# Layout of the first sequence's values moved ahead of one weight piece on GpSimd, and one weight piece moved behind four masks

## The edit

In the list of the head, `build.0` moves from behind `piece_rest.6` to the front, ahead of `piece_rest.5`. `piece_rest.6` moves from behind `piece_rest.5` to behind `window.3`, the mask of the fourth head. The copy of piece 6 on ScalarE (`split`) is no longer the last instruction before the head; it comes behind `square.0`, ahead of the copies of pieces 7 to 10. No instruction is added or removed.

```diff
         head_order = (
-            "score.0 piece_rest.5 up3.0 rest_turn.0 piece_rest.6 gate_rows.0 gate_rows.1 build.0 "
+            "score.0 build.0 piece_rest.5 up3.0 rest_turn.0 gate_rows.0 gate_rows.1 "
             "out_bias.0 log_rows.0 route_b.0 up1.0 build.1 gate.0 log_rows.1 plain.0 gate_rows.2 "
             "gate_rows.3 route_c.0 damp.0 rest_keep.0 window.0 damp.1 rest_store.0 damp.2 window.1 "
-            "correlate.0 count_rest.0 gate_rows.4 damp.3 route_d.0 window.2 square.0 window.3 log_rows.2 "
-            "split.7 split.8 correlate.1 piece_rest.7 split.9 route_e.0 score.1 split.10 piece_rest.8 "
+            "correlate.0 count_rest.0 gate_rows.4 damp.3 route_d.0 window.2 square.0 window.3 piece_rest.6 "
+            "log_rows.2 split.6 split.7 split.8 correlate.1 piece_rest.7 split.9 route_e.0 score.1 split.10 piece_rest.8 "
             "gates_turn.0 correlate.2 damp.4 correlate.3 silu.0 score.2 piece_rest.9 square.1 glu.0 up1.1 "
...
             gene_logs(1)
             expose(1)
-            split(6)
```

## What the kernel has to compute

```python
xn = layernorm(x)                                   # x: (8, 256, 128)
# attention, 16 heads of 8, m[i, j] = (j <= i) & (j >= i - 128)
g, v = heads(xn @ Wg.T + bg), heads(xn @ Wv.T + bv)
corr = (g_i . g_j) / (|g_i| |g_j| + 1e-8) * m
corr = (corr + 1) / 2
denom = mean_j(corr) + 0.5
fitness = 1 / (denom * sum_i(1 / denom))
attn = softmax(where(m, corr * fitness_i, -1e10))
a = (attn @ v) @ Wo.T + bo
# experts
weights, indices = top_k(softmax(xn @ Wr), 4)       # each expert takes its first C pairs only
y = sum over chosen e of weight_e * ((silu(xn @ W1[e]) * (xn @ W3[e])) @ W2[e])
z = (silu(xn @ Ws1) * (xn @ Ws3)) @ Ws2
x = x + a + y + z
```

## The kernel as it stood

| | |
|---|---|
| median of 3 runs | 328.7 us (327.95 to 330.79) |
| the profiled execution: its time, its span | 330.99 us, 329.1 us |
| busy, share of the span: PE, DVE, ACT, POOL | 88%, 84%, 78%, 70% |
| granted TensorE clock over the span | 0.951 |
| granted clock, 24 to 42 / 42 to 51 / 51 to 60 / 60 to 78 us | 0.79 / 0.69 / 0.60 / 0.91 |
| POOL busy in 42 to 51 / 51 to 60 us | 7.39 of 9.00 / 9.00 of 9.00 us |
| ACT busy in 42 to 51 / 51 to 60 us | 5.54 of 9.00 / 8.10 of 9.00 us |
| PE busy in 42 to 51 / 51 to 60 / 145 to 212 us | 6.89 of 9.00 / 7.80 of 9.00 / 65.63 of 67.00 us |

### Profiler output for the unedited kernel

How to read it: one execution, slowest core, us unless ns; L and a number is a source line. 1 busy time by engine, 2 the same in 40 slices (tenths; PEclk the granted TensorE clock), 3 DMA queues, 4 the chain that set the end, 5 groups by cost and what they waited for, 6 DMA issues and landing times.

```text
span 329.1 us, 8584 instructions
## 1 busy us (share of the span) xinstructions
PE 288.5 (88%) x2225; PEld 206.2 (63%) x2225; DVE 275.4 (84%) x537; ACT 255.4 (78%) x601; POOL 229.4 (70%) x384
## 2 busy tenths in 40 slices
PE   0476478979999999999999989999999899999973
PEld 0376345646676767577767766776677666767742
DVE  3899976797897988897979888979798889898982
ACT  2477959786996798789878978897789698968811
POOL 5305569995975985798759857976698588867720
PEclk9998775989999999999999999999999999999995
DMA  5928424574785466459865784559557556755100
GB/s 170 390 90 204 87 46 97 150 228 153 173 230 149 113 177 168 121 127 176 220 154 116 183 181 106 138 148 229 142 131 190 152 123 138 183 130 113 27 0 33
DMA packets 31368, 48.41 MB, mean 147 GB/s; under 512 B 4080, under 2 KB 11760, under 8 KB 31344
## 3 DMA queue, kind: packets, MB, share of 16 engines
q1 hardware_dynamic: 31344, 48.14, 58.3%
HBM read 44.58 MB, written 3.54 MB: 146 GB/s over the span
## 4 chain that ended last, share of the span: by engine, by line
PE 59%; DVE 20%; issue 7%; ACT 7%; POOL 3%; DMA 3%; SPq 0%; DVEq 0%; ACTq 0%; POOLq 0%
PE H L1357 9%; PE U L1295 9%; PE H L1359 7%; PE H L1358 7%; PE S L1272 5%; PE Y L1371 4%; PE Y L1373 3%; PE Y L1372 3%; PE TA L1309 2%; DMA row_log<-logs_dram 2%; DVE num L1087 2%; PE TB L1339 2%; DVE hidden_lo L1015 2%; DVE num L1091 2%; DVE num L1081 2%
## 5 line engine op out<-in xcount | busy, mean ns | idle before, releaser
L604 POOL TENSOR_TENSOR xT<-xT,up_stage 128x512 f32<-128x512 f32 x64 | 91.1, 1424 | 25.6 <-DVE xT L1047 22.2
L593 POOL TENSOR_SCALAR_AFFINE_SELECT damp<-damp 128x256 f32<-128x256 f32 x128 | 64.5, 504 | 32.8 <-ACT damp L737 32.7
L1026 DVE SCALAR_TENSOR_TENSOR corr<-damp,S 128x384 f32<-128x384 f32 x128 | 67.0, 548 | 14.4 <-POOL damp L595 8.0
L768 ACT ACTIVATE corr<-corr 128x384 f32<-128x384 f32 x128 | 65.7, 515 | 15.1 <-DVE corr L1026 15.0
L735 ACT ACTIVATE damp<-row_log,key_log 128x256 f32<-128x256 f32 x128 | 64.2, 501 | 6.4 <-issue 3.5
L1015 DVE TENSOR_TENSOR hidden_lo<-xT,hidden_hi 128x512 fp32r<-128x512 f32 x68 | 67.5, 993 | 1.0 <-ACT hidden_hi L759 0.8
L1357 PE MATMUL H<-x_hi,up_hi 128*128 (+1 forms) x136 | 63.1, 464 | 5.9 <-issue 2.5
L1047 DVE TENSOR_TENSOR xT<-xT,H 128x512 f32<-128x512 f32 x68 | 46.3, 681 | 10.6 <-PE H L1359 6.6
L1359 PE MATMUL H<-x_hi,up_lo 128*128 (+1 forms) x136 | 54.6, 401 | 0.0
L1358 PE MATMUL H<-x_lo,up_hi 128*128 (+1 forms) x136 | 54.4, 400 | 0.0
L737 ACT ACTIVATE damp<-row_log,key_log 128x128 f32<-128x128 f32 x128 | 50.3, 393 | 0.0
(11 more groups left out here) (184 smaller groups left out, 424.8 us busy)
## 6 DMA issues: line engine op xcount, KB each, us to landing
row_log<-logs_dram SPq DMA_DIRECT2D x32, 512.0 KB, 5.7
up_stage<-gates_dram SPq DMA_DIRECT2D x128, 128.0 KB, 4.4
key_query<-planes_dram SPq DMA_DIRECT2D x48, 128.0 KB, 3.6
planes_dram<-planes SPq DMA_DIRECT2D x4, 512.0 KB, 3.5
x<-tokens_in SPq DMA_DIRECT2D x4, 256.0 KB, 5.0
tokens_out<-x SPq DMA_DIRECT2D x4, 256.0 KB, 2.3
up_stage<-up_in SPq DMA_DIRECT2D x2, 384.0 KB, 7.1
corr<-up_in SPq DMA_DIRECT2D x2, 384.0 KB, 7.1
```

The costliest lines, as they stand in the source:

```text
L593: nc.gpsimd.affine_select(out=t[:, 0:3:2, :], in_=t[:, 0:3:2, :], compare_op=ALU.is_ge, fill=outside, base=0, pattern=[[0, 2], [1, P]], ch ...
L604: nc.gpsimd.tensor_tensor(hidden[hidden_slot[k]], hidden[hidden_slot[k]], gate_row[slot][:, :], ALU.mult).then_inc(gated_done.sem, 1)
L768: nc.scalar.activation(corr2[g % 2][:, h, :], corr[g % 2][:, h, :], ACT.Square, scale=0.5).then_inc(squared2.sem, 1)
L1026: nc.vector.scalar_tensor_tensor(out=corr[g % 2][:, h, :], in0=damp[k % T_RING][:, :, :].rearrange("p a b -> p (a b)"), scalar=1.0, in1=S[ ...
```

## Forecast, written ahead of the run

The loop is bound by TensorE and keeps its length; in the head GpSimd sets the pace, and its low parts end about 1.0 us earlier: 328.7 - 1.0 = 327.7 us, range 326.0 to 330.0 us.

## On the chip

Run time went down by 0.81%.

| | before | after |
|---|---|---|
| median of 20 runs | 329.12 us (326.92 to 332.80) | 326.48 us (324.63 to 331.54) |
| ratio, 95% interval | | 0.9919 (0.9895 to 0.9943) |
| profiled execution: time, span | 330.99, 329.1 us | 328.48, 326.4 us |
| granted TensorE clock over the span | 0.951 | 0.964 |

The change makes the kernel 0.8% faster, 2.7 us (0.0081 x 329), with an interval from 1.9 to 3.5 us. The forecast was 1.0 us. The ratio is taken from fast runs alone, which leaves out three of the changed kernel's 20, those over 1.5% above its fastest.

The account below looks back on a forecast made before the run.

Parts of the forecast that it names:

- the wait that the change removes: Head, ScalarE: with the layout no longer behind piece 6, the first decay tile can start at 42.0 instead of 46.16 us.
- The end of the routing: Head, VectorE: busy with the routing until 46.0 us, so the first product gains only the 1.87 us it idled.
- the prediction's own path, through GpSimd: Head, GpSimd: piece 7 starts near 49.8 instead of 50.76 us, so the chain of low parts ends about 1.0 us earlier.
- What the end follows: Head: ScalarE and VectorE are 1.6 to 1.8 us ahead, but GpSimd lets through only its smaller figure, about 1.0 us.
- The rival: Head: decay tiles start no earlier, piece 6's 1.83 us become pure delay, about 330.5 us; slower by over 1%: chance 0.08.

## Looking back

### Why the prediction had the direction right and the size wrong

**What made the kernel faster.** Moving piece 6 behind the four masks did. With that move alone, the layout left in its place, the kernel took 0.9910 of the time before (0.9874 to 0.9946), the whole gain; with the layout moved alone it took 0.9968 (0.9928 to 1.0007). GpSimd's work on piece 6 had held up two engines: VectorE, where one addition of the routing took 1.13 us longer beside the subtraction, and ScalarE, whose decay tiles waited for the layout behind it. The moments that follow are counted in each trace from the start of the routing's exponent on ScalarE, since the whole head shifts from one execution to the next. After the change the first decay tile starts 4.3 us earlier and the first product of scores and decay 3.0 us (on the span's own time, 44.48 us where it was 47.87). ScalarE's first square is 3.8 us earlier, its first Silu 3.05 us and TensorE's second expert pair, which needs that Silu, 2.76 us. In the 12 us behind the pair's start TensorE is busy 11.83 us before and 12.00 us after. The kernel became 2.7 us faster (ratio 0.9919, 0.9895 to 0.9943). One run ties the time to these moments: the changed kernel with one routing operation done twice on VectorE, which puts the routing's end and the first product back by 1.25 and 1.26 us and the Silu by 1.25, measured 0.9992 of the kernel before (0.9954 to 1.0030), that is, the gain was gone.

**The forecast and the outcome.** The measured 326.48 us lies in the predicted range of 326.0 to 330.0 us, near its lower edge, and the gain is 2.7 us where 1.0 us was forecast. The direction and the wait that the change removes were right; one term of the sum was too small.

**The wait that the change removes: right.** The prediction said that the first decay tile could start at 42.0 instead of 46.16 us, because its layout had to queue behind piece 6 on GpSimd. It started at 41.48. It also said that the low part of piece 5 would end 0.6 us later, unfelt by TensorE. It ended no later at all (38.53 us where it was 39.22), since the layout took 1.14 us instead of 1.6 and filled the time in which GpSimd had waited for ScalarE's copy. With the layout moved behind piece 5 again the ratio was 0.9910, the same within the interval.

**The end of the routing: the step that failed.** The prediction took VectorE as busy with the routing until 46.0 us and so gave the first product only the 1.87 us that VectorE had idled. But the routing was that long because of piece 6: one instruction took 1.75 us beside GpSimd's subtraction, ending 0.42 us after it, and 0.62 us with the subtraction gone. That is 1.13 us of the step; the rest came from the head starting 0.4 us earlier in this trace. The product gained 3.4 us, not 1.87. The same mis-sizing put the end of ScalarE's square, and with it the start of its copy of piece 6, at 47.1 (the copy started at 45.49) and the low part of piece 7 at 49.8 (it was 48.16). Counted from the exponent, GpSimd came to piece 7 2.2 us earlier (7.11 us against 9.31), not 1.0. So with this one term put right, the prediction's own path, through GpSimd, gives 2.2 us, which lies inside the measured 1.9 to 3.5 us.

**What the end follows: a step that looks wrong and isn't settled.** The prediction said that of two chains, GpSimd's low parts and the one through ScalarE and VectorE, the end would follow GpSimd's, which gained less. Two runs lean against that. With only the layout moved, GpSimd came to piece 7 nearly as early as after the change (7.36 against 7.11 us from the exponent, 9.31 before), but the kernel gained 1.1 us, not 2.7; what lagged were the first product (5.33 against 3.43 us) and the second expert pair (11.26 against 10.38). With piece 6's low part cut to 16 of 768 columns, GpSimd was another 1.2 to 1.6 us earlier and the ratio went only from 0.9919 to 0.9903. But the intervals are wide: the first run's leaves a gain of up to 2.4 us, and the second may be up to 1.8 us faster than the changed kernel. And with one routing operation done twice, the chain that ended last runs through GpSimd from 46.0 to 59.7 us. One line misled: the wait of TensorE's second expert pair, put down to GpSimd's low part. That pair needs no piece that was open; it needs the Silu, which had ended 0.14 us before.

**The rival: did not come true.** The prediction's way to the other side was that something else would hold the decay tiles, for about 330.5 us. Nothing did; ScalarE went from the routing's exponent straight to the first tile.

**The granted clock: its share isn't settled.** The profiled clocks are 0.951 before and 0.964 after, and TensorE's busy time fell from 288.5 to 286.2 us for the same 2,225 instructions, so in these two traces the clock goes with the gain. Among the runs with a clock of 0.971 or more the order of the kernels stays: the mean span is 325.8 us for three of the kernel before, 325.6 us for three with the routing operation done twice, 324.8 us for four with the layout alone, 323.6 us for ten of the changed kernel (2.2 us less than before) and 323.2 us for five with piece 6 moved alone. Between 0.962 and 0.966 it is less clear: 326.1 us for 22 runs of the kernel before, 326.2 us for eight of the changed kernel, or 324.9 us for the five of them that the ratio counts. And the changed kernel reaches 0.971 in ten of 20 runs, the kernel before in three of the 52 that have a clock on record. So part of the 2.7 us may come from the clock, and whether the change itself brings the better clock isn't shown.

**What stays open.** How the 3.0 us of the first product divide between the shorter routing and the earlier mask was not isolated: keeping piece 6 in front of the masks brings both costs back at once, and writing the stalled instruction in another form left the stall. Nor was the first product parted from the routing's end. With one routing operation done twice, 1.26 us cost 2.4 us, with 0.9 to 3.9 us left by the intervals. That kernel's Silu and second pair are still 1.8 us earlier than in the kernel before, and yet it is at most 1.5 us faster, so these moments alone don't account for the time. One thing that blurs it is seen in the traces: from the second pair to the first output store the changed kernel took 89.1 us and the kernel before 88.4, with a granted clock of 0.52 and 0.70 in the 6 us behind the pair; with the layout alone it was 89.8 us and 0.50.

### What to carry to other kernels

Before a busy stretch of an engine is taken as fixed in a sum, look at what the other engines do beside its long instructions: if one of a kind takes 0.6 us in one place and 1.75 in another, the neighbour is part of its price, and moving the neighbour can move the end of the stretch. Where two chains leave a stretch, check the claim "this one sets the end" against the semaphores that the next instruction really waits for, not against the releaser that the profile names. And when the place of a stretch shifts by microseconds from one execution to the next, count from a landmark inside it, not from the start of the span.

### What the runs showed of the hardware

- In these traces VectorE instructions with two inputs in SBUF wait out a GpSimd subtraction that started first. In the kernel before, the 128x384 `ranked` addition started at 43.28 and ended at 45.03 us, 0.42 us after the subtraction that ended at 44.61; after the change `spare` ended at 48.62 us, 0.41 us after a subtraction. With no subtraction beside it the addition takes 0.56 to 0.71 us. The reduction ahead of it, with one input, ran its usual 0.55 us in the kernel with the layout alone, and so did the subtraction that started 0.09 us behind it (1.83 us). The Trainium skill, page "SBUF — State Buffer", section "Who interferes with whom", says that such a VectorE instruction contends with a GpSimd instruction that reads SBUF, and that whoever comes first holds the pair of ports for its whole instruction; the trace agrees, with 1.13 us of extra time here.
- The form of the instruction doesn't help: as scalar_tensor_tensor the addition took 1.74 us beside the subtraction.
- It also goes the other way: where VectorE's `spare` multiplication had started first (48.47 us, in the kernel with piece 6's copy put back), GpSimd's subtraction of 128x768 at 48.66 took 2.11 us instead of 1.83; with the scan done twice, a mask beside the second scan took 0.57 us instead of 0.41, and the next, beside the comparison that follows (`above`), 0.61 us instead of 0.29.
- TensorE's granted clock falls from its upper level (2.4 GHz) to the lower (1.2 GHz) and comes back in stretches whose place differs between executions and kernels of the same work. Before the change it was at 0.50 from 38 to 44 us and again from 48 to 58, with a stretch at 1.00 between; after, it was at 0.50 from 41 to 43, stood at 1.00 from 44 to 50, when TensorE was idle from 47 to 49 us, and was at 0.50 from 51 to 57. The same matmul of 512 columns shows it: 0.63 us at 0.50 and 0.40 us at 1.00.

The windows of 5 us behind the last point (window, length, busy us of PE, PEld, DVE, ACT, POOL with their instructions, granted clock, DMA share, GB/s), kernel before and then after:

```profile
51.00:56.00 5.00, 3.81 (x13) 2.52 (x13) 2.29 (x5) 4.97 (x11) 5.00 (x5) 0.50 0.54 111
```

```profile
46.00:51.00 5.00, 2.50 (x19) 1.72 (x18) 4.59 (x7) 4.97 (x10) 4.88 (x5) 0.94 0.62 147
51.00:56.00 5.00, 5.00 (x26) 3.01 (x27) 3.14 (x5) 4.70 (x12) 5.00 (x7) 0.50 0.00 0
```

From 51 to 56 us TensorE was busy 3.81 of 5.00 us before and all of it after, at the low clock in both.
